# Attention over graph edges: TensorE's sums move ahead of its expansion, and its set numbers are read four at a time

### What does this kernel compute?

```python
def rel_gat(W, a_s, a_d, b, mask):           # for each of 4 relations
    x = (node_inp @ W).reshape(N, H, D)      # N = 6250, H = 8, D = 16
    es = jnp.einsum('nhd,hd->nh', x, a_s)
    ed = jnp.einsum('nhd,hd->nh', x, a_d)
    logit = jax.nn.leaky_relu(es[src] + ed[dst], NEG_SLOPE)
    ...
    p = jnp.exp(logit - mx[dst]) * mask[:, None]
    den = jax.ops.segment_sum(p, dst, num_segments=N)
    alpha = p / jnp.where(den > 0, den, 1.0)[dst]
    msg = alpha[..., None] * x[src]
    out = jax.ops.segment_sum(msg, dst, num_segments=N)
```

### What does the change do?

TensorE's tick begins with the sums of turn t-5, then come the expansion and the transposes of turn t-2. The expansion's set numbers are read in every turn, four of them, directly ahead of the expansion's waits; a tick at a multiple of four no longer reads 16 numbers for the next four turns. VectorE's reads stay as they are.

```diff
-            windows = Windows(nc, pe, mybir.EngineType.PE, K.reg_kw, KWINDOWS - 1, U, RG, 2)
+            windows = Windows(nc, pe, mybir.EngineType.PE, K.reg_kw, KWINDOWS - 1, U, 1, 0)
...
-            pipeline(pe, GROUPS, RG, [(2, expand), (5, sums), (2, turn_back)])
+            pipeline(pe, GROUPS, RG, [(5, sums), (2, expand), (2, turn_back)])
```

### What did one profiled run look like?

How to read it: one execution, slowest core, us unless ns; L and a number is a source line. 1 busy time by engine, 2 the same in 40 slices (tenths; PEclk the granted TensorE clock), 3 DMA queues, 4 the chain that set the end, 5 groups by cost and what they waited for, 6 DMA issues and landing times. The chain is left out here.

```text
span 5180.2 us, 102507 instructions
## 1 busy us (share of the span) xinstructions
PE 3355.6 (65%) x17643; PEld 2303.1 (44%) x17644; DVE 3694.1 (71%) x11391; ACT 1174.5 (23%) x2421; POOL 3390.4 (65%) x2907
## 2 busy tenths in 40 slices
PE   5322222221477777557887888787887787878768
PEld 2111111111366666534555555454554455545547
DVE  7686555556677777877877777777777777777764
ACT  3100000001333333532222222222222222222221
POOL 3677777777444443005888888888888878888870
PEclk9655555555688888778999999999999999999989
DMA  6566666664466666337888888888888888888875
GB/s 189 173 193 194 192 195 191 194 193 136 94 158 157 158 158 161 117 121 194 184 182 181 180 179 179 177 182 179 178 179 178 181 180 180 178 179 178 181 147 156
DMA packets 714037, 891.76 MB, mean 172 GB/s; under 512 B 112381, under 2 KB 544481, under 8 KB 713726
## 3 DMA queue, kind: packets, MB, share of 16 engines
q0 software_dynamic: 217200, 396.10, 37.6%
q1 hardware_dynamic: 439758, 392.80, 26.6%
q10 hardware_dynamic: 56976, 101.87, 6.4%
HBM read 652.30 MB, written 238.06 MB: 172 GB/s over the span
## 5 line engine op out<-in xcount | busy, mean ns | idle before, releaser
L1629 POOL DMA_INDIRECT sums<-msg_bsum,k_sidx x831 | 1322.4, 1591 | 285.3 <-issue 240.7
L1766 PEld LDWEIGHTS msg_both_ps<-msg_onehot,msg_hid 128*128 128x128 f32 x3712 | 551.5, 206 | 1216.1 <-DVE msg_bsum L1673 686.6
L1643 POOL DMA_INDIRECT msg_ga<-ab,k_bsrc x832 | 826.9, 994 | 349.7 <-issue 199.4
L1779 PE MATMUL msg_pre_ps<-msg_rw,msg_lt 128*128 128x512 f32 x1856 | 1030.1, 639 | 9.2 <-DMA msg_rw<-ab 9.2
L1731 ACT ACTIVATE msg_low_ps<-msg_xs 128x512 f32<-128x512 f32 x928 | 558.0, 601 | 1985.0 <-DVE msg_xs L1700 1970.8
L680 POOL DMA_INDIRECT max_xe<-rows,l_index x832 | 810.9, 975 | 261.2 <-issue 253.3
L1766 PE MATMUL msg_both_ps<-msg_onehot,msg_hid 128*128 128x64 f32 x3712 | 615.9, 292 | 514.0 <-DVE msg_bsum L1673 500.0
L1710 DVE TENSOR_TENSOR msg_hid<-msg_xs,msg_low_ps 128x512 f32<-128x512 f32 x928 | 635.8, 685 | 89.8 <-ACT msg_low_ps L1731 72.3
L1768 PE MATMUL msg_both_ps<-msg_hid,msg_same 128*128 128x256 f32 x1856 | 653.8, 436 | 0.0
L1699 DVE TENSOR_TENSOR msg_xs<-msg_pre_ps,msg_ga 128x256 f32<-128x256 f32 x928 | 390.2, 420 | 361.6 <-issue 149.8
L1023 POOL TENSOR_TENSOR att_px<-l_outside,att_p 128x544 f32<-128x544 f32 x257 | 285.4, 1111 | 435.2 <-PE att_sum_ps L1135 303.1
(11 more groups left out here) (297 smaller groups left out, 4804.5 us busy)
## 6 DMA issues: line engine op xcount, KB each, us to landing
msg_rw<-ab SPq DMA_DIRECT2D x928, 128.0 KB
l_outside<-xe SPq DMA_DIRECT2D x1028, 72.0 KB, 2.4
xe<-max_xe SPq DMA_DIRECT2D x104, 576.0 KB, 3.0
max_src<-srcs ACTq DMA_DIRECT2D x104, 512.0 KB, 3.9
att_keyrow<-key ACTq DMA_DIRECT2D x257, 128.0 KB, 3.3
msg_lt<-in_efT SPq DMA_DIRECT2D x928, 32.0 KB
rows<-node_rows SPq DMA_DIRECT2D x50, 288.0 KB
max_begin<-begin ACTq DMA_DIRECT2D x104, 128.0 KB
```

The lines of the kernel that those rows point to most:

```text
L1629: pool.indirect_dma_start(T.sums[k % 2], bass.IndirectOffsetOnAxis(ap=K.sidx[:, k:k + 1], axis=0), bsum[:, (k + 1) % SB, :], None, compute ...
L1643: pool.indirect_dma_start(ga[:, (k + 1) % RB, :], None, T.ab, bass.IndirectOffsetOnAxis(ap=K.bsrc[:, k:k + 1], axis=0)).then_inc(s_ga[k % ...
L1766: pe.matmul(fwd_ps[u % 2][:, q * WIN:(q + 1) * WIN], hid[:, b % 2, u, HID + q * P:HID + (q + 1) * P], onehot[:, b, u, :], start=True, stop ...
L1779: pe.matmul(pre_ps[u % 2][:, :], lt[:, b, u, :], rw[:, b % 2, u, :], start=True, stop=True).then_inc(s_pre, 1)
```

### How fast was the old version?

| what | value |
|---|---|
| time, median of 3 runs | 5188.45 us (5185.74 to 5194.14) |
| profiled execution, time and span | 5182.15 us, span 5180.2 us |
| busy share of the span: PE, DVE, ACT, POOL | 65%, 71%, 23%, 65% |
| the sums (L1135) run from and to | 1359.5 to 2054.7 us |
| busy from 1700 to 1800 us: PE, DVE, ACT, POOL | 78.09, 74.33, 31.29, 42.21 us |
| granted TensorE clock there | 0.83 of full speed |
| DVE L1065, idle before it by issue, 1500 to 1950 us | 58.2 us in 40 times, the longest 2.6 |
| POOL L1023, waiting for PE L1135 there | 199.8 us in 112 times |
| PEld L1118, idle before it by issue there | 50.5 us in 41 times |

### What was expected?

VectorE was taken to bound the attention stage. Losses of 2.45 and 1.0 us a round, less some 0.8 absorbed, made 2.6 us, times 32 about 83 us: 5270 us, range 5210 to 5335.

### Did it help?

Change in run time: +2.3%.

The changed kernel takes 5310.75 us (median of 4 runs, 5306.03 to 5310.99), against 5187.09 us before: a ratio of 1.0234, 95% interval 1.0216 to 1.0252. It is slower by about 124 us. The profiled execution has a span of 5309.0 us.

What follows compares the result with a forecast made beforehand.

Steps and rivals of the forecast that it cites:

- a reduction that waits for an expansion queued behind the sums: Attention stage: VectorE's reduction waits for TensorE's expansion, now behind the second half of the sums; slower by over 0.2%, chance 0.85.
- an expansion 0.29 us late: Hand-over of TensorE's expansion to VectorE's reduction: about 1733.49 us against a reduction start of 1733.20, before counting the read.
- up to 0.1 us of slack: Other turns of VectorE and TensorE already have this much slack, which reduces the loss in each turn.
- the read would show only 0.1 to 0.2 us of its 0.33: TensorE's read of four set numbers behind the sums: 0.33 us estimated, 0.1 to 0.2 showing behind queued matmuls.
- a loss of about 0.35 us: Loss per turn from the late expansion and the read, in seven turns of eight: 2.45 us a round.
- two turns at the slower matmul pace would add 0.5 us each on top: After VectorE's long pause, two turns run with slower TensorE matmuls, about 0.5 us more each, 1.0 us a round.
- some 0.8 us a round of transfer waits would be absorbed: Waiting for transfers in the attention stage may absorb some 0.8 us a round of the added time.
- 2.45 + 1.0: Forecast loss a round: 2.45 us from seven turns of eight, 1.0 us from two turns at the slower matmul pace.
- 2.6 was forecast: Net loss a round of eight turns, after some 0.8 us absorbed; times 32 rounds about 83 us.
- TensorE's old read of 16 numbers mostly cost nothing: TensorE's pause of about a microsecond every four turns mostly falls where it would have waited for a sum buffer.
- the expansion might come in time because TensorE's queue hides it: Rival: no late expansion, earlier sums release GpSimd and transfers; 1.7 us a round, 55 us, 5134 us; faster chance 0.09.

### Why was the prediction right, and which terms it had too small or too large?

**The main cause is a loop of one turn between VectorE and TensorE, made by the order.** VectorE's last addition of a turn frees a sum buffer, TensorE makes the second half of its sums in it, and only behind that comes the expansion that VectorE reduces near the start of its next turn. The change alone took the kernel from 5187.09 to 5310.75 us. With the same order and the same reads, but with the expansion made for one turn further on, it took 5178.26 us beside 5178.96 us for the kernel before: the whole loss hung on that one turn of lead.

**That the time would rise, and by which path: right.** The forecast was 5270 us, from 5210 to 5335, with a reduction that waits for an expansion queued behind the sums. The wait of the reduction for the expansion rose from 2.8 to 146.7 us in the stage, and the stage from 695.2 to 817.9 us. The loop without the read also has about the size that was forecast: the sum had an expansion 0.29 us late, less up to 0.1 us of slack, and with the read moved ahead of the sums a full-clock turn takes 2.47 us, 0.26 us more than the 2.21 us of such turns before.

**That the read would show only 0.1 to 0.2 us of its 0.33: too small.** This is the term that missed most. The 0.33 us for four numbers came out right, with some luck: it was an eighth of VectorE's pause of 2.60 us for 32 numbers, but of that pause the read itself is 2.10 us, and a read has a fixed part, which an eighth leaves out. The trace has the read as an instruction of its own on TensorE's queue (count: shortest, median and longest ns).

```profile
L147 PEldq TENSOR_LOAD <-l0a_reg_kw x257: 327/333/517, 1352.7 to 2170.1; - x129
```

But it shows twice at the full clock. The expansion starts 0.80 us after the half of the sums and not 0.57, so 0.23 us of the read show, a little over the 0.1 to 0.2 forecast. And then its four matmuls come 0.57 us long and not 0.31 to 0.33, which the forecast did not have. That the sequencer has lost its lead there and feeds them one by one fits this, but no run shows it directly. With the read moved ahead of the sums the two were 0.56 and 0.31 us and the turn fell from 2.97 to 2.47 us, 0.50 us for a read of 0.33; the kernel took 5228.62 us beside 5178.96, a loss of 50 us in place of 124. In the full-clock turns the forecast had a loss of about 0.35 us, against about 0.75 (2.97 us for turns that took about 2.2).

**That two turns at the slower matmul pace would add 0.5 us each on top: too large for this kernel.** They take 3.03 us at a clock of 0.50 (1.2 GHz), only 0.06 us above the full-clock turn with its 1.00 (2.4 GHz), because the read and the slow issue hide behind slow matmuls. The two are alternatives and not a sum. Without the read in the loop the difference is 0.56 us, near the 0.5 that was forecast: 3.03 against 2.47. Nor are such turns only the two after the pause: in the changed kernel's round a third, from 1747.17 to 1750.20 us, was mostly at the lower clock too. The lower clock is no cause of the loss by itself: turns at the full clock alone went from about 2.2 to 2.97 us.

**That some 0.8 us a round of transfer waits would be absorbed: right.** VectorE's waits for the edge rows fell from 29.9 to 3.9 us, 0.8 us in each of 32 rounds. Put together from one round before and one after, the seven turns without VectorE's pause take 20.87 us instead of 15.68, 5.19 more, where 2.45 + 1.0 was forecast; the turn with the pause takes 4.78 us instead of 5.67, 0.89 less. That is 25.65 - 21.35 = 4.30 us, where 2.6 was forecast. The round before was one of the shorter: over 29 rounds the mean went from 21.64 to 25.61 us, 3.97 more.

**That TensorE's old read of 16 numbers mostly cost nothing: borne out.** VectorE, which bounds the stage, waited for TensorE's sums and expansions only 11.3 us in all before (8.5 and 2.8), and with the long read changed to four short ones and the old order kept, the kernel took 5176.45 us beside 5178.96 us. That comparison shows that the one form costs no more than the other; no run had TensorE without reads. Inside the loop it is another matter: with the new order and the long read the kernel took 5321.78 us beside 5178.96, a turn with the read 3.76 us and one without it 2.49 us at the full clock. In the new order, the size of the read moved the loss by 19 us (143 against 124), and its place moved it by 74 us (124 against 50).

**That the expansion might come in time because TensorE's queue hides it: it did not.** The Trainium skill, "TensorE: Matmul & The Clock Gate", section "Step-by-step: what each phase is for", states that weight loads are pulled ahead of matmuls in flight while matmuls keep program order. The trace agrees: the expansion's matmuls start 0.80 us after the second half of the sums, behind it in every turn shown.

### What carries over to other kernels?

When two engines hand work back and forth, follow each order of stages for a cycle: what this operation waits for, and how many turns later its consumer needs what is queued behind it. An operation put behind one that waits for the consumer's own last step has lost its lead, even if all engines have idle time; one turn more of lead brings all of it back. A read into registers is cheap where the engine waits anyway, and dear between a wait and the work that someone waits for: here a read of 0.33 us cost a turn 0.50 us, as it also spread out the matmuls behind it.

### What did the runs show of the hardware?

- A read of set numbers takes TensorE's sequencer 0.333 us for four and 1.107 us for 16 (medians in the traces): a small fixed part and 0.065 us a number. The Trainium skill, "DMA: Bandwidth & Descriptors", section "Latency and other measured facts", gives about 600 ns as the floor of such a load; here the measured 0.333 us decides.
- The same four expansion matmuls spread over 0.31 us without a read ahead of them and over 0.57 us right behind a read, of four numbers or of 16, all at the full clock.
- The granted clock was at 0.50 in the turns after VectorE's pause of 2.59 us, in which TensorE stood idle for 2.23 us. With the long read in the loop, where TensorE stood idle for 0.86 us, it was 0.56 from 1723 to 1730 us. But in the changed kernel it was at 0.50 again from 1748 us on, ahead of the next pause, and in the three turns before that no idle time of TensorE's matmuls was longer than 0.43 us. So a long pause is not the only thing behind which it falls.
